# Denser joining of counts and relation halves, own terms between the count products, and fewer stashed halves in a four-layer graph kernel

## The diff under test

Layer 1: three halves run ahead of the joined loop instead of six, 98 halves take four pairs each, none runs behind, and there are four pairs of slots instead of three (784 windows instead of 792). Count layers: `project` and `projected` go; the own term is transposed and multiplied by TensorE four blocks at a time, in fourteen steps between the count products, through the spare bank, and copied by ScalarE; VectorE adds the bias to all blocks at once. Attention: 44 halves are stashed instead of 50, the 57 others are spread over the turns, go through four buffers, and two of them are gathered ahead of the maxima; the halves are worked in their own order. The diff, cut:

```diff
-STASHED = HALVES // 2
...
+TURNS = HALVES // 2
+STASHES = 22
+FRESH = [(i + 1) * (TURNS - STASHES) // TURNS > i * (TURNS - STASHES) // TURNS for i in range(TURNS)] * 2 + [True]
+FRESH_HALVES = [half for half in range(HALVES) if FRESH[half]]
+STASH_HALVES = [half for half in range(HALVES) if not FRESH[half]]
+STASHED = len(STASH_HALVES)
+AHEAD = 2
...
-WLOOPS = 44
-WPH = 9
-WN = 2 * WPH * WLOOPS
+WLOOPS = 49
+WPH = 8
+CN = 2 * WPH * WLOOPS
+WN = 792
...
+CPAIRS = 4
...
-CSLOTS = 6
+CSLOTS = 8
...
+OWN = 4
+OWN_ROUNDS = -(-NB // OWN)
+OWN_FIRST, OWN_EVERY = 10, 20
...
+        of_two = [sum(it % 4 == u for it in range(HALVES)) for u in (2, 3)]
+        fresh_keys = [(message[2], gathered[1][2], of_two[0] * 16 * HALF), (message[3], gathered[1][3], of_two[1] * 16 * HALF),
+                      (message[0], gathered[4][0], STASHES * 16 * HALF), (message[1], gathered[4][1], STASHES * 16 * HALF)]
...
-            for half in range(STASHED):
-                if half >= 2:
-                    pool.wait_ge(stored[half % 2], half // 2 * 16)
-                keys_half(half, half % 2)
-            pool.wait_ge(prefix_stored, 16)
-            pool.wait_ge(ends_ready, 1)
-            for b in range(NB):
-                nc.gpsimd.indirect_dma_start(in_max[:, b, :], None, prefix_tab,
-                                             bass.IndirectOffsetOnAxis(ap=ends_i[:, b:b + 1], axis=0)).then_inc(in_max_loaded, 16)
-            for i in range(HALVES - STASHED):
-                if i < 2:
-                    pool.wait_ge(stored[i], 16 * (STASHED // 2))
-                else:
-                    pool.wait_ge(msg_ready, 2 * i - 3)
-                keys_half(STASHED + i, i % 2)
+            for n, half in enumerate(STASH_HALVES):
+                if n >= 2:
+                    pool.wait_ge(stored[n % 2], n // 2 * 16)
+                keys_half(half, rows[:, n % 2], gathered[4][n % 2])
+            for n, half in enumerate(FRESH_HALVES):
+                if n == AHEAD:
+                    pool.wait_ge(prefix_stored, 16)
+                    pool.wait_ge(ends_ready, 1)
+                    for b in range(NB):
+                        nc.gpsimd.indirect_dma_start(in_max[:, b, :], None, prefix_tab,
+                                                     bass.IndirectOffsetOnAxis(ap=ends_i[:, b:b + 1], axis=0)).then_inc(in_max_loaded, 16)
+                if 2 <= n < 4:
+                    pool.wait_ge(stored[n - 2], 16 * (STASHED // 2))
+                if n >= 4:
+                    pool.wait_ge(msg_ready, FRESH_HALVES[n - 4] + 1)
+                to, arrived, _ = fresh_keys[n % 4]
+                keys_half(half, to, arrived)
...
-            project(1, X, ln_groups, 4 * GROUPS, by_group=True)
+            def own_terms(a):
+                for r in range(OWN_ROUNDS):
+                    n = min(OWN, NB - r * OWN)
+                    act.wait_ge(own_step[a], 2 * r + 1)
+                    nc.scalar.copy(lhs_slot[:, 0:n, :].rearrange("p b f -> p (b f)"), aux[:, 0:n * P]).then_inc(own_copied[a], 1)
+                    act.wait_ge(own_step[a], 2 * r + 2)
+                    nc.scalar.copy(Y[:, r * OWN:r * OWN + n, :].rearrange("p b f -> p (b f)"), aux[:, 0:n * D]).then_inc(own_copied[a], 1)
+            own_terms(2)
             sums_to_lhs(2)
-            project(2, T, x_ready[2], 1)
+            own_terms(3)
             sums_to_lhs(3)
...
+            def count_windows(j, halves):
                 for i in range(WPH):
-                    for h in range(2):
-                        if i == (2, 6)[h]:
-                            prepare_half(1, j * 2 + (2 * WFIRST + 1 + h), (1 + h) % 2, HALF)
+                    if i % (WPH // 2) == 1 and i // (WPH // 2) < halves:
+                        h = i // (WPH // 2)
+                        prepare_half(1, j * 2 + (WFIRST + 1 + h), (WFIRST + 1 + h) % 2, HALF if halves == 2 else REST)
                     w = j * (2 * WPH) + 2 * i
-                    make_counts(w + 2, (i + 1) % PAIRS)
+                    make_counts(w + 2, (i + 1) % CPAIRS)
                     flush_counts(w, j * WPH + i, 2 * i % CSLOTS, j * (32 * 2 * WPH // CSLOTS) + 32 * (1 + 2 * i // CSLOTS))
-            for it in range(2 * (WFIRST + WLOOPS) + 1, HALVES):
-                prepare_half(1, it, it % 2, min(HALF, STEPS - it * HALF))
+            with dve.Fori(0, WLOOPS - 1) as j:
+                count_windows(j, 2)
+            count_windows(WLOOPS - 1, 1)
...
-                projected(a - 1, bias)
                 if a == 2:
                     part_deg = T[:].rearrange("p b f -> p (b f)")
                     V.memset(part_deg[:, QN * QD:NP], 0.0)
                     for g in range(AGROUPS):
                         n = min(AQ, QN - g * AQ)
+                        if g == AGROUPS - 1:
+                            dve.wait_ge(own_copied[a], 2 * OWN_ROUNDS)
+                            then(V.tensor_tensor(Y[:], Y[:], bias[:, None, :].to_broadcast([P, NB, D]), ALU.add))
...
                 if a == 3:
-                    dve.wait_ge(product_read[a - 1], NB + 1)
+                    dve.wait_ge(own_copied[a], 2 * OWN_ROUNDS)
+                    then(V.tensor_tensor(Y[:], Y[:], bias[:, None, :].to_broadcast([P, NB, D]), ALU.add))
                     then(V.tensor_tensor(Y[:], Y[:], X[:], ALU.add))
                 dve.wait_ge(node_product_ready[a], GROUPS)
-                dve.wait_ge(product_read[a - 1], NB + 1)
...
+            with dve.Fori(0, 2) as j:
+                for i in range(TURNS):
+                    n = sum(FRESH[0:i]) if FRESH[i] else i - sum(FRESH[0:i])
+                    if FRESH[i]:
+                        keys, arrived, until = fresh_keys[n % 4]
+                        landed = j * ((TURNS - STASHES) // 4 * 16 * HALF) + (until + (n // 4 + 1) * 16 * HALF)
+                    else:
+                        keys, arrived, landed = stash_rows[:, n % 2], stash_in[n % 2], j * (STASHES // 2 * 16) + (n // 2 + 1) * 16
+                    attend(j * TURNS + i, i % 2, arrived, landed, keys, more=j * (TURNS // 2) + (i + 1) // 2)
...
                 half(0, 0, 0, HALF)
                 half(1, 0, 1, HALF)
+                turn_nodes(0, 3)
                 half(2, 0, 2, HALF)
-                half(3, 0, 3, HALF)
-                turn_nodes(0, 3)
-                half(4, 1, 0, HALF)
                 turn_nodes(3, NODE_ROUNDS)
-                half(5, 1, 1, HALF)
-                for _ in range(PAIRS):
+                for _ in range(CPAIRS):
                     pe.nop().then_inc(counts_added, 1)
+                def half_with_pairs(j, h, n):
+                    def between(k):
+                        if k % 2:
+                            count_pair(j * (2 * WPH) + (h * (WPH // 2) + k // 2), h * (WPH // 2) + k // 2)
+                    it = WFIRST + h
+                    half(j * 4 + it, j + it // 4, it % 4, n, between)
                 with pe.Fori(0, WLOOPS // 2) as j:
                     for h in range(4):
-                        def between(k):
-                            first = h // 2 * WPH + h % 2 * (HALF // 2)
-                            if k % 2:
-                                count_pair(j * (2 * WPH) + (first + k // 2), first + k // 2)
-                            if h % 2 and k == HALF - 1:
-                                count_pair(j * (2 * WPH) + (h // 2 * WPH + WPH - 1), WPH - 1)
-                        it = 2 * WFIRST + h
-                        half(j * 4 + it, j + it // 4, it % 4, HALF, between)
-                for it in range(2 * (WFIRST + WLOOPS), HALVES):
-                    half(it, it // 4, it % 4, min(HALF, STEPS - it * HALF))
+                        half_with_pairs(j, h, HALF)
+                half_with_pairs(WLOOPS // 2, 0, HALF)
+                half_with_pairs(WLOOPS // 2, 1, REST)
+                for k in range(REST // 2, WPH // 2):
+                    count_pair(WLOOPS // 2 * (2 * WPH) + WPH // 2 + k, WPH // 2 + k)
...
+            def own_step_of(a, h, W, e):
+                r, second = e // 2, e % 2
+                if e:
+                    pe.wait_ge(own_copied[a], e)
+                for k in range(min(OWN, NB - r * OWN)):
+                    if second:
+                        last = M.matmul(aux[:, k * D:(k + 1) * D], lhs_slot[:, k, :], W[:], start=True, stop=True)
+                    else:
+                        last = M.transpose(aux[:, k * P:(k + 1) * P], h[:, r * OWN + k, :], ident[:])
+                last.then_inc(own_step[a], 1)
+            def count_products(a, h, W):
                 M.matmul(acc[:, (NB - 1) * D:NB * D], zeros[:, 0:P], zeros[:, 0:P], start=True, stop=True)
                 for g in range(AGROUPS):
                     turn, n = (a - 2) * AGROUPS + g, min(AQ, QN - g * AQ)
                     for b in range(NB):
                         last = M.matmul(acc[:, g * AQ * QD:(g * AQ + n) * QD], h[:, b, :], counts_buf[:, u, 0:n, b * QD:(b + 1) * QD],
```

(122 more changed lines are left out.)

## The program it belongs to

```python
x = _layernorm(x + _L0_gnn_ref(x, src, dst, edge_weight, ...))     # segment_sum(w * (x @ W)[src], dst) + b
x = _layernorm(x + _L1_gnn_ref(x, edge_index, edge_type_8, ...))   # H[src, type] + b[type], added at dst, norm
x = _layernorm(x + _L2_gnn_ref(x, src, dst, ...))                  # two layers: h @ W_self + mean(h[src]) @ W_neigh + b
x = _layernorm(x + _L3_gnn_ref(x, src, dst, ...))                  # attention with 4 heads, softmax over in-edges
```

## Where the time went without the edit

| what | value |
|---|---|
| median of 3 runs | 3719.43 us (3713.3 to 3723.32) |
| profiled execution: own time, span | 3716.82 us, 3714.7 us |
| PE (TensorE) busy | 2663.1 us, 72% of the span |
| DVE (VectorE) busy | 2839.3 us, 76% |
| ACT (ScalarE) busy | 1423.5 us, 38% |
| POOL (GpSimd) busy | 2215.2 us, 60% |
| chain that ended last, by engine | DVE 26%, POOL 25%, PE 22%, issue 19% |

### One profiled run, no edit

How to read it: one execution, slowest core, us unless ns; L and a number is a source line. 1 busy time by engine, 2 the same in 40 slices (tenths; PEclk the granted TensorE clock), 3 DMA queues, 4 the chain that set the end, 5 groups by cost and what they waited for, 6 DMA issues and landing times.

```text
span 3714.7 us, 74697 instructions
## 1 busy us (share of the span) xinstructions
PE 2663.1 (72%) x13590; PEld 2154.9 (58%) x13591; DVE 2839.3 (76%) x8367; ACT 1423.5 (38%) x3425; POOL 2215.2 (60%) x2263
## 2 busy tenths in 40 slices
PE   0799999989746666666666389894887712778774
PEld 0677777754334555545455368783887602777774
DVE  5899999970447888888888689207999823999998
ACT  0699999950106666666666110101000000222221
POOL 2688888840067777777767400003777777777774
PEclk6899999999866665665656679896656755777776
DMA  6233333358224444444444436353777643666563
GB/s 125 83 119 118 119 119 120 120 218 299 101 82 128 138 137 137 135 135 134 136 132 136 167 138 255 146 220 93 239 240 237 216 156 115 193 195 194 191 198 102
DMA packets 363613, 582.08 MB, mean 157 GB/s; under 512 B 63088, under 2 KB 285966, under 8 KB 357232
## 3 DMA queue, kind: packets, MB, share of 16 engines
q1 hardware_dynamic: 297736, 443.21, 35.2%
q0 software_dynamic: 53680, 109.61, 11.5%
q10 hardware_dynamic: 12144, 28.65, 2.1%
HBM read 368.84 MB, written 212.39 MB: 156 GB/s over the span
## 4 chain that ended last, share of the span: by engine, by line
DVE 26%; POOL 25%; PE 22%; issue 19%; DVEq 5%; DMA 1%; ACT 1%; SPq 1%; ACTq 0%; POOLq 0%
POOL arena L576 22%; DVE arena L921 6%; PE aux L1323 5%; DVE T L1062 4%; DVE arena L884 4%; PE acc L1417 4%; PE acc L1391 4%; PE acc L1402 4%; DVE arena L913 3%; DVE arena L875 2%; PE acc L1301 2%; DVE arena L877 1%; POOL hout L570 1%; PE acc L1378 1%; POOL arena L570 1%
## 5 line engine op out<-in xcount | busy, mean ns | idle before, releaser
L576 POOL DMA_INDIRECT arena<-key_tab,idx_src x808 | 820.1, 1015 | 715.7 <-DMA key_tab<-Y 458.4
L1402 PE MATMUL acc<-arena 128*128 128x200 f32 x3168 | 654.9, 348 | 32.5 <-DVE arena L884 8.7
L560 POOL TENSOR_SCALAR arena<-T,arena 128x128 f32<-128x128 f32 x594 | 562.9, 957 | 150.0 <-PE acc L1402 119.3
L570 POOL DMA_INDIRECT arena<-rel_tab,idx_rel x406 | 397.6, 979 | 375.0 <-DMA rel_tab<-T 242.1
L1402 PEld LDWEIGHTS acc<-arena 128*128 128x128 f32 x3168 | 513.3, 189 | 174.2 <-issue 117.5
L1323 PE MATMUL aux<-arena 128*128 128x200 bf16 x1584 | 314.4, 348 | 289.4 <-DVE arena L921 289.2
L570 POOL DMA_INDIRECT hout<-rel_tab,idx_rel x400 | 389.1, 973 | 145.2 <-issue 117.5
L921 DVE SCALAR_TENSOR_TENSOR arena<-arena,src_block,aux 128x200 f32<-128x200 f32 x792 | 333.1, 421 | 139.7 <-PE aux L1323 77.8
L1323 PEld LDWEIGHTS aux<-arena 128*128 128x128 bf16 x1584 | 170.1, 127 | 390.5 <-DVE arena L921 375.9
L645 ACT ACTIVATE arena<-T,arena 128x200 f32<-128x200 f32 x992 | 386.7, 446 | 0.0
L678 ACT ACTIVATE arena<-cell_no,arena 128x128 bf16<-128x128 f16 x1191 | 385.5, 386 | 0.4 <-ACT arena L688 0.2
(11 more groups left out here) (288 smaller groups left out, 3868.0 us busy)
## 6 DMA issues: line engine op xcount, KB each, us to landing
weight_tab<-arena SPq DMA_DIRECT2D x792, 100.0 KB, 1.7
count_tab<-arena SPq DMA_DIRECT2D x792, 100.0 KB
arena<-count_tab SPq DMA_DIRECT2D x24, 3200.0 KB, 10.4
arena<-rel_rows SPq DMA_DIRECT2D x101, 512.0 KB
arena<-lo_rows SPq DMA_DIRECT2D x100, 512.0 KB, 4.5
arena<-weight_tab SPq DMA_DIRECT2D x24, 1600.0 KB, 7.5
stash<-arena ACTq DMA_DIRECT2D x50, 512.0 KB, 5.0
T<-stash SPq DMA_DIRECT2D x50, 512.0 KB, 3.7
```

Of the source, the lines that this page charges most:

```text
L560: nc.gpsimd.tensor_scalar(hot_key[:, w % HOTS, 1, :], cell_no[:, 0:P], key_col[:, 1, w:w + 1], weight_col[:, 1, w:w + 1], ALU.is_equal, AL ...
L570: nc.gpsimd.indirect_dma_start(message[it % 4][:, k, :], None, rel_tab.rearrange("n (r f) -> (n r) f", r=R), bass.IndirectOffsetOnAxis(ap= ...
L576: nc.gpsimd.indirect_dma_start(rows[:, p, k, :], None, key_tab, bass.IndirectOffsetOnAxis(ap=idx_src[:, t:t + 1], axis=0)).then_inc(gather ...
L1402: last = M.matmul(acc[:, i % WSLOTS * 512:i % WSLOTS * 512 + CW], hot_key[:, i % HOTS, k, :], key_cell[:, i % HOTS, k, :], start=k == 0, s ...
```

## Expected

GpSimd's gathers were to bound the relation layer and the attention, VectorE's reductions, with TensorE close behind, layer 2's products, TensorE layer 3. 3719.4 - 40 - 16 - 11 = 3652, put at 3655 us for friction, range 3628 to 3695.

## Timing with the edit

The edit saved 1.7% of the run time.

The changed kernel takes 3654.23 us (median of 4 runs, 3653.19 to 3655.46) against 3720.07 us: a ratio of 0.9825, 95% interval 0.9808 to 0.9842, or some 66 us. The page after, parts 1 and 4: busy time with its share of the span, and the chain that ended last.

What follows compares the result with a forecast made beforehand.

Steps and rivals of the forecast that it cites:

- 3 us lost to friction: Whole kernel: the terms sum to 3652 us, put at 3655 us for some friction at the seams between stages.
- GpSimd becomes the only bound of layer 1: Relation layer: with eight pairs VectorE needs about 19.5 us for two halves, GpSimd's gathers 20.1 us, so only GpSimd bounds.
- The stage ends 40 us earlier: Relation layer: at 1.255 us a gather it ends at about 2060 us plus landing, 40 us ahead of 2105 us.
- The own terms add 8 to 10 us to TensorE, the copies are hidden, 16 and 11 us remain: Count layers: projections of 22 and 21 us go, TensorE gets 8 to 10 us; net 16 us layer 2, 11 layer 3.
- The number of gathers ends the attention, so the earlier begin brings nothing: Attention: begins some 45 us earlier, but the last of 833 gathers still sets the end; gain counted zero.
- The strongest way to slower: the gathers behind the maxima block on buffers: Attention: about 440 fresh gathers block on message buffers while VectorE is held, could end at 3735 us; slower 0.04.
- the term of nothing: Attention: its share of the forecast gain, counted as zero because VectorE only waits longer.

## Review

### Why the prediction landed where it did, and which steps missed

The forecast was 3655 us: 40 us less in layer 1, 16 and 11 us less in the two count layers, nothing in the attention, and 3 us lost to friction. Measured were 3654.23 us; the traces give 27.8, 20.3 and 9.8 us, and 8.0 us between first and last key gather, with 4.7 us lost in small pieces ahead of the first key gather and behind the last. Layer 1 was forecast 12 us too high, the first count layer 4 us and the attention 8 us too low. The mechanisms of layer 1 and of the count layers were right; that the number came out within 1 us is luck, as these errors cancelled.

The main cause of the gain is that work which had been length of its own was laid beside work that an engine had to do anyway. In the count layers the projections stood alone for 22 and 21 us; inside the products they cost TensorE 10.6 us a layer. With this part alone the kernel took 3687.79 us against 3717.95 us, 30.2 us less. In layer 1 GpSimd waited 41.3 us for the aggregating matmuls inside the joined loop, and seven halves were left to run behind it; with four pairs of windows to a half all the way, no gather waits longer for them than the 0.3 us that lie before any gather, and first to last gather takes 1028.4 us instead of 1063.8 us. With this part alone the kernel took 3689.39 us, 28.6 us less. The attention's part alone gave the remaining 10.2 us.

- *GpSimd becomes the only bound of layer 1.* Held for the loop, with the pairs close behind. TensorE now waits 74.5 us for gathers between 1130 and 2000 us, and with an eighth fewer gathers the stage ended 47 us earlier; but then the pairs of windows took 19.3 us for two halves, where the gathers take 20.3 us.
- *The stage ends 40 us earlier.* This is the step that missed, by 12 us. The last gather came 33.7 us earlier, as the first came 1.7 us later and a gather took 870 / 687 = 1.266 us and not 1.255 us. The forecast had taken the whole wait for the matmuls off the pace, although each wait holds the gap of 0.306 us that lies before any gather; with only the 31.4 us above that gap taken off, the kernel before gives (920 - 31.4) / 701 = 1.268 us, beside the 1.266 us measured. Over 741 gathers the difference is some 8 us. And the work behind the last gather grew from 6.3 to 12.2 us, because the last half now has pairs of windows in it and one pair behind it. The forecast took the tail behind the last gather to be what it was.
- *The own terms add 8 to 10 us to TensorE, the copies are hidden, 16 and 11 us remain.* 10.6 us each, a little above the estimate, with no wait ahead of them. In a = 3 9.8 us remained. In a = 2 it was 20.3 us: VectorE's reductions began 22 us sooner after layer 1's sums and got only 3.7 us longer from first to last start, as part of TensorE's added time went into the 4 us by which it had been less busy than VectorE.
- *The number of gathers ends the attention, so the earlier begin brings nothing.* The first half held, and the term of nothing was 8 us too low. With only 44 stashed halves, four key buffers and the new order of turns put in, the turns began 39.5 us earlier (some 45 us were forecast) and the end came 8.5 us earlier (10.2 us in the medians), by which the gathering itself got shorter. What the forecast did not see is that the kernel before was within 12 us of VectorE's own length, 546.6 us from the maxima to the sums: with 52 halves stashed in place of 44 the last gather was no longer the end and the kernel took 3692.1 us, 38 us more. The earlier begin itself was hardly needed. By an estimate from these numbers, turns that began 556.7 us behind the first gather, as in the kernel before, would end at 556.7 + 546.6 = 1103.3 us, and the gathers end the stage at 1109.4 us; no run tried this.
- *The strongest way to slower: the gathers behind the maxima block on buffers.* It did not happen; GpSimd waits for no turn in the attention of the kernel after. It did wait, 22.0 us in four pieces, with 52 stashed halves.

What stays open is why GpSimd's 833 gathers of the attention got 8 to 9 us shorter with the same number of them. As far as the runs show, it goes with the new order, the four buffers or the code of the turns, and not with the earlier begin: with 52 stashed halves the turns began later behind the first gather than in the kernel before, 597.0 us instead of 556.7 us, and yet first to last gather took 1092.0 us without the 22.0 us of waiting. In the kernel before GpSimd stopped three times for 2.0 to 2.1 us during the turns, where the gap before a gather is 0.3 us; that is some 5 us of the 8, and its key gathers took 3.1 us more in sum than those of the kernel after. With the attention's part alone it made no such stop there. The trace names no cause for the stops, and the three things were not tried apart.

### What to carry to other kernels

When two engines run a loop together, look at what each waits for in total, not only at the chain that ended last: in the old attention the chain rightly named GpSimd, but VectorE had only 8 to 12 us of room in 559. Measure the other engine's own length (here by taking an eighth of the gathers away) before choosing how much to do ahead: the stage ends at the later of the two, and a choice on the wrong side of the crossing cost 38 us. Work that only stands ahead of a long run of matmuls can be cut into steps between them: here 43 us ahead of the products became 21.2 us of TensorE's busy time among them, and a spare bank and an idle ScalarE hid the copies.

### What the runs showed of the hardware

When nothing holds them, GpSimd's gathers are on record for 0.94 us each with a gap of 0.30 us, so an engine that never stops shows as 76% busy. Beside the attention's turns they came slower, one in 1.33 us in the kernel after and one in 1.36 us in the kernel before. The record of a gather ends long before its rows are there. The last gather of the kernel after by the timeline, and the longest of the chain's last pieces (start, duration):

```profile
3606.11 0.94 POOL L588 DMA_INDIRECT hout<-key_tab,idx_src  x1 [0.30 <-issue]
...
3606.11 4.04 DMA hout<-key_tab,idx_src
3610.25 1.44 DVE arena L1237 x4
3611.93 3.78 PE acc L1547 x16
```

The last gather starts at 3606.1 us and its rows are in 4.04 us later. The Trainium skill, page Perfetto Trace Analysis, section DMA Instruction — SWDGE (GPSIMD), says that the profiler's end there is the end of the making of descriptors and not of the data movement; the trace agrees in that the record ends after 0.94 us and the rows land after 4.04 us.

From the maxima to the sums VectorE took 546.6 us in two kernels that differ in order, begin and number of gathers, though it is busy only 506 us of it. The waits that the trace names with 52 stashed halves, apart from the one for the maxima, come to under 10 us of the other 41 us; what fills the rest is not shown.
